# An MoE-style feed-forward kernel on one Trainium2 core: the last product of a tile placed behind y, its scaling behind the residual sum

## Chip, core and metric

The kernel runs on one core of a Trainium2 chip. The metric is device time in microseconds (us). All times below are of the kernel before the change.

## What is computed

Cut from the reference; x has 4 x 512 rows (tokens) of 512 numbers:

```python
def _layernorm(x, axis=-1, eps=1e-05):
    m = jnp.mean(x, axis=axis, keepdims=True)
    v = jnp.var(x, axis=axis, keepdims=True)
    return (x - m) / jnp.sqrt(v + eps)
...
    expert_ids = jnp.minimum(tid // tokens_per_expert, E - 1)
    for e in range(E):
        g = jax.nn.silu(jnp.einsum('bsd,fd->bsf', hidden_states, Wg[e]))
        u = jnp.einsum('bsd,fd->bsf', hidden_states, Wu[e])
        y = jnp.einsum('bsf,df->bsd', g * u, Wd[e])
        out = jnp.where((expert_ids == e)[..., None], y, out)
...
    bw = binarize_weight(weight)     # sign(weight) * mean |row of weight|
    return jnp.einsum('bsi,oi->bso', x, bw) + bias
...
x = x + _L0_xattn_ref(_layernorm(x, axis=-1), itok_BxS_13_99985, ctx_2048, ctx_2048, ctx_2048)
x = x + _L0_ffn_ref(_layernorm(x, axis=-1), L0_ffn_weight, L0_ffn_bias)
```

Wg, Wu and Wd are the same tensor, ctx_2048, with four experts of 512 x 512. So for each expert there are two products only: z = h ctx^T (g and u are both made of it) and y = (silu(z) z) ctx. The last product, called m here, is the normalized result times the signs of weight.

## The kernel before, in words

Rows are sorted by expert (gathered by an indirect DMA), which gives 16 tiles of 128 rows, and 19 items, since a tile in which an expert ends is worked on once for each of its experts. Item i goes through z and y; tile j then goes through m. An item's z and y are made from a rounded part (hi) and the rest (lo) of both factors, 12 matmuls of 512 columns each; m has 8 in float16.

The order is written by hand: each engine runs one function whose `body(i)` for i = 3 to 17 issues work of several items at once, and semaphores connect the engines. Every engine works off its own queue in order. LAG is 5, so body i handles the first layer of item i, and of the second layer the tiles i-6 to i-4:

- PE (`body` L910): z of item i (`product1` L844), m of tile i-6 (`product3_parts` L890, matmuls L900), y of item i-1 (`product2` L871), a transposition of gu of item i (L819). z needs the copy hT and the gate of the item before; y needs gT_hi, gT_lo and the residual sum of the item before; m needs the transposed parts of its tile.
- ACT (`body` L449): silu(i) L413, part_hi(i-5) L442, the copy into hT for item i+1 L427, norm1(i+2) L402, part1_hi(i+2) L421, gT_hi(i) L434, norm2(i-4) L447. In bodies 10 and 12 two sign tables are copied as well (L469).
- DVE (`body` L699): gate(i) L690, part_lo(i-5) L675, the scaling of m of tile i-6 (`scale_normed` L678, L684), part1_lo(i+2) L667, stats1(i+3) L641, the residual sum of item i-1 L655, stats2(i-4) L660 and L662, gT_lo(i) L647.
- POOL (`body` L360): the constants of norm1(i+2), which are a variance L310 and a power L313 giving rs1; `finish` (L337) of tile i-6, which adds the scaled m to the row (L344) and issues the scatter of the rows to DRAM (L349); then `constants2` (L326) of tile i-4 by the same two lines, giving rs2; then the bias of tile i-4 (L335).
- SP: the transposes by DMA of the second layer's parts (tile i-5, L265) and of the first layer's (item i+2, L257). From item 7 on h reaches PE by the latter: norm1, part1_hi (ACT), part1_lo (DVE), DMA transpose, copy into hT (ACT).

part_hi(i-4) in ACT's next body waits for rs2(i-4):

```python
                act.wait_ge(s_rs2, j + 1)
                act.wait_ge(s_h2, j + 1)
                a.activation(parts[j % 2][:, 0:D], h2[:], ACT.Identity, scale=rs2[:, j:j + 1]).then_inc(s_part_hi, 1)
```

and it stands in front of the copy into hT. POOL's body:

```python
                if has(i + 2, NI):
                    constants1(i + 2)
                if has(i - LAG - 1, NT):
                    finish(i - LAG - 1, half)
...
                if has(i - LAG + 1, NT):
                    constants2(i - LAG + 1)
                    add_bias(i - LAG + 1)
```

The functions that the change touches:

Of the kernel before, what the change touches and what calls it, by code (L numbers as in the profile page):

```python
# [29 lines left out]
NT = T // P  # L30
# [5 lines left out]
LAG = E + 1  # L36
# [6 lines left out]
def xattn_ffn(nc, x, token_ids, ctx_t, weight, weight_t, bias, out):  # L43
# [5 lines left out]
    with ctx:  # L49
# [146 lines left out]
        def tile_of(buf, j):  # L196
            return buf[:, bass.ds(j * D, D)]
# [13 lines left out]
        def h_hi(i):  # L211
            return h2T_hi if i == 1 else hT_hi

        def h_lo(i):
            return h2T_lo if i == 1 else hT_lo

        def has(j, n):

            return 0 <= j < n

        def at_least(eng, s, n):

            if n > 0:
                eng.wait_ge(s, n)

        def load(eng, table, j, top):

            return eng.value_load(table[0:1, bass.ds(j, 1)], min_val=0, max_val=top)
# [294 lines left out]
        def _(dve):  # L523
# [113 lines left out]
            def stats1(j, tile):  # L637

                if j < NT:
                    dve.wait_ge(s_rows[j], 16)  # L640
                v.bn_stats(bn1[:, j], tile_of(xs, tile)).then_inc(s_bn1, 1)  # L641
                dve.wait_ge(s_bn1, j + 1)
                v.bn_aggr(mv1[:, j], bn1[:, j]).then_inc(s_stats1, 1)

            def rest(lo, ps, hi, s_hi, s_lo, j):
                at_least(dve, s_hi, j + 1)
                v.tensor_tensor(lo[:], ps[:], hi[:].bitcast(f32), ALU.subtract).then_inc(s_lo, 1)  # L647

            def residual(j, tile, ps=ps_y):


                dve.wait_ge(s_h, min(j + E, NI))
                at_least(dve, s_x1, j)
                at_least(dve, s_y, j + 1)
                v.tensor_tensor(tile_of(xs, tile), ps[:], tile_of(xs, tile), ALU.add).then_inc(s_x1, 1)  # L655

            def stats2(j):

                dve.wait_ge(s_x1, j + E)
                v.bn_stats(bn2[:, j], tile_of(xs, j)).then_inc(s_bn2, 1)  # L660
                dve.wait_ge(s_bn2, j + 1)
                v.bn_aggr(mv2[:, j], bn2[:, j]).then_inc(s_stats2, 1)  # L662

            def make_part1_lo(j):

                dve.wait_ge(s_part1_hi, j - FIRST_BY_DMA + 1)
                v.scalar_tensor_tensor(parts1[:, D:], h[:], rs1[:, j:j + 1], parts1[:, 0:D],  # L667
                                       ALU.mult, ALU.subtract).then_inc(s_part1_lo, 1)

            def make_part_lo(j):  # L670

                if j >= 2:
                    dve.wait_ge(s_partsT[j % 2], 16 * (j // 2))
                dve.wait_ge(s_part_hi, j + 1)
                v.scalar_tensor_tensor(parts[j % 2][:, D:], h2[:], rs2[:, j:j + 1], parts[j % 2][:, 0:D],  # L675
                                       ALU.mult, ALU.subtract).then_inc(s_part_lo, 1)

            def scale_normed(j):  # L678

                if j == 0:  # L680
                    dve.wait_ge(s_alpha, 16)
                dve.wait_ge(s_m, j + 1)
                at_least(dve, s_out, j)
                v.tensor_tensor(scaled[:], ps_m[:], alpha2[:], ALU.mult).then_inc(s_scaled, 1)  # L684

            def gate(i):

                at_least(dve, s_silu, i + 1)
                at_least(dve, s_gT_ps, i)
                v.scalar_tensor_tensor(gu[:], z_bank(i)[:], z_scale(i), silu[:], ALU.mult, ALU.mult)\  # L690
                 .then_inc(s_gu, 1)
# [7 lines left out]
            def body(i):  # L699

                next_tile = load(dve, item_tile, i + 3, NT - 1) if has(i + 3, NI) else None
                prev_tile = load(dve, item_tile, i - 1, NT - 1) if has(i - 1, NI) else None
                if has(i, NI):
                    gate(i)
                if has(i - LAG, BY_DMA):
                    make_part_lo(i - LAG)
                if i + 1 < FIRST_BY_DMA:
                    rest(h_lo(i + 1), ps_hT, h_hi(i + 1), s_hT_hi, s_hT_lo, i + 1)
                if has(i - LAG - 1, NT):
                    scale_normed(i - LAG - 1)  # L710
                if FIRST_BY_DMA <= i + 2 < NI:
                    make_part1_lo(i + 2)
                if i in SIGNS:
                    dve.wait_ge(s_wt_raw, 16)
                    for k in SIGNS[i]:
                        v.tensor_scalar(half_sign16[:, k], wt_raw[:, k], 0.0, -0.5, ALU.is_lt, ALU.add)\
                         .then_inc(s_sign16, 1)
                if has(i + 3, NI):
                    stats1(i + 3, next_tile)
                if has(i - 1, NI):  # L720
                    residual(i - 1, prev_tile)
                if has(i - LAG + 1, NT):
                    stats2(i - LAG + 1)
                if has(i, NI):
                    rest(gT_lo, ps_gT, gT_hi, s_gT_hi, s_gT_lo, i)
# [29 lines left out]
            for i in range(3, LAST_ITEM):  # L755
                body(i)
# [41 lines left out]
        def _(pe):  # L798
# [23 lines left out]
            def transpose1(j):  # L822
                at_least(pe, s_h, j + 1)
                at_least(pe, s_hT_lo, j)
                transpose(ps_hT, lambda b: h[:, b * P:(b + 1) * P]).then_inc(s_hT_ps, 1)

            def by_hi(ps, hi, ct, expert, start=False, stop=False, cols=slice(0, D), prepared=None):

                for k in range(KD):
                    if prepared is not None:  # L830
                        pe.wait_ge(s_prep_lo, prep_no[prepared, k] + 1)
                    block = ct[:, bass.ds(expert * (KD * D) + k * D + cols.start, cols.stop - cols.start)]
                    last = t.matmul(ps[:, cols], hi[:, k * P:(k + 1) * P], block, start=(start and k == 0),  # L833
                                    stop=(stop and k == KD - 1))
                return last

            def by_lo(ps, lo, expert, stop=True, cols=slice(0, D)):
                for k in range(KD):
                    block = ct_hi[:, bass.ds(expert * (KD * D) + k * D + cols.start, cols.stop - cols.start)]
                    last = t.matmul(ps[:, cols], lo[:, k * P:(k + 1) * P], block, start=False,  # L840
                                    stop=(stop and k == KD - 1))
                return last
# [23 lines left out]
            def transpose_g(i):  # L866
                at_least(pe, s_gu, i + 1)
                at_least(pe, s_gT_lo, i)
                transpose(ps_gT, lambda b: gu[:, b * P:(b + 1) * P]).then_inc(s_gT_ps, 1)

            def product2(j, expert, between=None):  # L871
                pe.wait_ge(s_gT_hi, j + 1)
                at_least(pe, s_x1, j)
                by_hi(ps_y, gT_hi, ct_hi, expert, start=True)
                by_hi(ps_y, gT_hi, ct_lo, expert)
                if between is not None:
                    between()
                pe.wait_ge(s_gT_lo, j + 1)
                by_lo(ps_y, gT_lo, expert).then_inc(s_y, 1)
# [10 lines left out]
            def product3_parts(j, ps=ps_m):  # L890

                if j == 0:
                    pe.wait_ge(s_sign16, KD)
                pe.wait_ge(s_partsT[j % 2], 16 * (j // 2 + 1))
                if j < LAST_TILE - 1:
                    at_least(pe, s_scaled, j)
                for part in range(2):
                    for k in range(KD):
                        block = partsT[j % 2][:, part * D + k * P:part * D + (k + 1) * P]
                        last = t.matmul(ps[:], block, half_sign16[:, k], start=(part == 0 and k == 0),  # L900
                                        stop=(part == 1 and k == KD - 1))
                last.then_inc(s_m, 1)

            expert = {}

            def load_expert(i):

                expert[i] = load(pe, item_expert, i, E - 1)

            def body(i):  # L910

                product1(i, expert[i])
                if i + 1 < FIRST_BY_DMA:
                    transpose1(i + 1)
                if i > LAG + 1:
                    product3_parts(i - LAG - 1)
                product2(i - 1, expert[i - 1])
                if i == LAG + 1:
                    product3_parts(0)
                load_expert(i + 1)  # L920
                transpose_g(i)

# [68 lines left out]
```

## Time and profile before

| | |
|---|---|
| median of 3 runs | 174.14 us (174.04 to 174.74) |
| profiled execution | 174.51 us, of which its span is 172.8 |
| granted TensorE clock in it | 0.998 of 2.4 GHz |
| busy, share of the span | PE 93%, DVE 72%, POOL 62%, ACT 56% |
| DMA | 22.48 MB, 130 GB/s mean |

PE is TensorE's matmuls, DVE is VectorE, ACT is ScalarE, POOL is GpSimd, SP issues DMAs. The share of busy time is a mean over the whole program; a matmul's end is modelled, so neighbouring PE rows overlap by a little, and distances from start to start say more than durations.

### The profile page before, as it was taken

How to read it: one execution, taken by the hardware profiler on the slowest of the kernel's cores; microseconds unless marked ns; L12 is line 12 of the kernel's file. 1: busy time of each engine (PE TensorE's matmuls, PEld its weight loads, DVE VectorE, ACT ScalarE, POOL GpSimd, SP SyncE). 2: the span in 40 equal slices, each digit the busy share in tenths (PEclk: the TensorE clock that was granted, in tenths of full speed). 3: DMA queues.
4: the chain of work that ended last, by engine and by line, in shares of the span. 5: the costliest groups of instructions: out<-in, count | busy, mean ns of one | idle time of the engine just before them, and what ended most of it. 6: DMA issues, size and time to landing. Idle time of an engine off the chain costs nothing.

```text
span 172.8 us, 2860 instructions
## 1 busy us (share of the span) xinstructions
PE 161.1 (93%) x759; PEld 113.9 (66%) x759; DVE 123.5 (72%) x251; ACT 96.0 (56%) x151; POOL 107.7 (62%) x155
## 2 busy tenths in 40 slices
PE   4998999999999999999999999999999979999860
PEld 1435787878888668686776667666767666888450
DVE  3989888887958577777676577657685846748770
ACT  5364697746383837466564847393839365444300
POOL 5176678783062588586775657565859585655872
PEclk9999999999999999999999999999999999999999
DMA  3949999743008453535445244535363734313413
GB/s 81 398 132 272 380 393 391 255 127 70 4 2 160 80 127 65 121 61 121 79 107 133 51 77 107 107 79 96 86 124 81 137 85 123 61 64 58 123 73 115
DMA packets 35215, 22.48 MB, mean 130 GB/s; under 512 B 29824, under 2 KB 29824, under 8 KB 35200
## 3 DMA queue, kind: packets, MB, share of 16 engines
q1 hardware_dynamic: 32640, 13.91, 33.8%
q0 software_dynamic: 2560, 8.39, 15.0%
q8 instruction: 7, 0.11, 0.4%
q14 instruction: 8, 0.07, 0.2%
HBM read 11.02 MB, written 4.20 MB: 88 GB/s over the span
## 4 chain that ended last, share of the span: by engine, by line
PE 35%; DMA 23%; ACT 13%; DVE 13%; issue 8%; POOL 4%; ACTq 1%; POOLq 1%; DVEq 0%; SPq 0%
DMA raw<-raw 19%; PE ps_z L833 9%; PE ps_y L833 9%; PE ps_y L840 4%; PE ps_z L840 4%; DVE raw L667 4%; ACT raw L421 4%; ACT h L402 4%; ACT hT L427 2%; DMA xs<-in_x,token_of 2%; PE ps_m L900 2%; PE ps_hT L819 2%; PE ps_gT L819 2%; DVE bn L660 2%; DVE xs L655 2%
## 5 line engine op out<-in xcount | busy, mean ns | idle before, releaser
L447 ACT ACTIVATE h<-xs,mv 128x512 f32<-128x512 f32 x16 | 11.6, 723 | 39.1 <-DVE mv L662 36.2
L310 POOL TENSOR_SCALAR var<-mv 128x1 f32<-128x1 f32 x35 | 10.8, 310 | 35.8 <-DVE mv L662 31.9
L900 PE MATMUL ps_m<-raw 128*128 128x512 f16 x112 | 26.6, 380 | 0.0
L833 PE MATMUL ps_z<-ct_hi,hT 128*128 x72 | 21.3, 417 | 1.9 <-ACT hT L427 1.4
L344 POOL TENSOR_TENSOR out_rows<-xs,scaled 128x512 f32<-128x512 f32 x14 | 18.9, 1351 | 6.6 <-issue 4.6
L302 POOL DMA_INDIRECT xs<-in_x,token_of x16 | 17.1, 1066 | 9.3 <-DVE token_of L593 5.3
L313 POOL TENSOR_TENSOR rs<-var,minus_half 128x1 f32<-128x1 f32 x35 | 20.4, 583 | 2.9
L833 PE MATMUL ps_y<-ct_hi,gT_hi 128*128 x72 | 22.1, 429 | 0.2 <-issue 0.2
L840 PE MATMUL ps_y<-ct_hi,gT_lo 128*128 x72 | 19.9, 398 | 0.0
L833 PE MATMUL ps_z<-ct_lo,hT 128*128 x72 | 19.9, 396 | 0.0
L840 PE MATMUL ps_z<-ct_hi,hT 128*128 x72 | 19.8, 397 | 0.0
L833 PE MATMUL ps_y<-ct_lo,gT_hi 128*128 x72 | 19.6, 394 | 0.0
L667 DVE SCALAR_TENSOR_TENSOR raw<-h,rs,raw 128x512 f16<-128x512 f32 x12 | 9.9, 823 | 13.4 <-ACT raw L421 13.4
L335 POOL TENSOR_TENSOR xs<-xs,bias_bc 128x512 f32<-128x512 f32 x15 | 19.3, 1286 | 0.0
L900 PEld LDWEIGHTS ps_m<-raw 128*128 128x128 f16 x112 | 9.9, 98 | 13.3 <-issue 1.9
L349 POOL DMA_INDIRECT out_rows_dram<-out_rows,token_of x14 | 15.6, 1118 | 4.0 <-POOL out_rows L344 4.0
L690 DVE SCALAR_TENSOR_TENSOR gu<-ps_z,minus_in_unit,silu 128x512 f32<-128x512 f32 x12 | 9.0, 750 | 11.4 <-ACT silu L413 11.4
L833 PEld LDWEIGHTS ps_y<-ct_hi,gT_hi 128*128 128x128 f32 x72 | 13.2, 190 | 4.1 <-issue 0.6
L833 PEld LDWEIGHTS ps_z<-ct_hi,hT 128*128 128x128 f32 x72 | 12.3, 188 | 5.5 <-issue 4.0
L833 PEld LDWEIGHTS ps_z<-ct_lo,hT 128*128 128x128 f32 x72 | 13.5, 188 | 3.5 <-issue 0.4
L833 PEld LDWEIGHTS ps_y<-ct_lo,gT_hi 128*128 128x128 f32 x72 | 13.5, 188 | 3.2
L840 PEld LDWEIGHTS ps_z<-ct_hi,hT 128*128 128x128 f32 x72 | 13.4, 188 | 3.2
(151 smaller groups left out, 293.8 us busy)
## 6 DMA issues: line engine op xcount, KB each, us to landing
raw<-in_ctx_t SPq DMA_DIRECT2D x4, 1024.0 KB, 8.0
w_raw<-in_weight SPq DMA_DIRECT2D x1, 1024.0 KB, 13.1
wt_raw<-in_weight_t SPq DMA_DIRECT2D x1, 1024.0 KB, 16.7
raw<-raw SPq DMA_TRANSPOSE x27, 3.1
xs<-in_x,token_of POOLq DMA_INDIRECT x16, 4.8
bias_bc<-in_bias SPq DMA_DIRECT2D x1, 256.0 KB, 17.4
alpha<-alpha_dram SPq DMA_DIRECT2D x1, 256.0 KB, 4.5
out_rows_dram<-out_rows,token_of POOLq DMA_INDIRECT x14, 4.7
```

The lines of the kernel that those rows point to most:

```text
L302: pool.indirect_dma_start(out=xs[:, j * D:(j + 1) * D], out_offset=None, in_=x, in_offset=bass.IndirectOffsetOnAxis(ap=token_of[:, j:j + 1 ...
L310: g.tensor_scalar(var[:, j:j + 1], mv[:, j, 1:2], EPS, unit ** -2, ALU.add, ALU.mult)\
L313: g.tensor_tensor(rs[:, j:j + 1], var[:, j:j + 1], minus_half[:], ALU.pow).then_inc(s_rs, 1)
L335: g.tensor_tensor(tile_of(xs, j), tile_of(xs, j), bias_bc[:], ALU.add).then_inc(s_xb, 1)
L344: g.tensor_tensor(out_rows[half][:], tile_of(xs, j), scaled[:], ALU.add).then_inc(s_out, 1)
L349: pool.indirect_dma_start(out=out, out_offset=bass.IndirectOffsetOnAxis(ap=places, axis=0), in_=rows, in_offset=None).then_inc(s_scattered ...
L447: a.activation(h2[:], tile_of(xs, j), ACT.Identity, bias=mv2[:, j, 0:1], scale=-1.0).then_inc(s_h2, 1)
L667: v.scalar_tensor_tensor(parts1[:, D:], h[:], rs1[:, j:j + 1], parts1[:, 0:D], ALU.mult, ALU.subtract).then_inc(s_part1_lo, 1)
L690: v.scalar_tensor_tensor(gu[:], z_bank(i)[:], z_scale(i), silu[:], ALU.mult, ALU.mult)\
L833: last = t.matmul(ps[:, cols], hi[:, k * P:(k + 1) * P], block, start=(start and k == 0), stop=(stop and k == KD - 1))
L840: last = t.matmul(ps[:, cols], lo[:, k * P:(k + 1) * P], block, start=False, stop=(stop and k == KD - 1))
L900: last = t.matmul(ps[:], block, half_sign16[:, k], start=(part == 0 and k == 0), stop=(part == 1 and k == KD - 1))
```

## The change

PE issues m of tile i-6 behind y of item i-1, for all tiles that `body` handles (tile 0 stood there already). DVE scales that m behind the residual sum of item i-1, in front of stats2(i-4), instead of in front of part1_lo(i+2). ACT, POOL and SP keep their orders, and so do the beginning and the tail.

```diff
@@ -706,8 +706,6 @@
                     make_part_lo(i - LAG)
                 if i + 1 < FIRST_BY_DMA:
                     rest(h_lo(i + 1), ps_hT, h_hi(i + 1), s_hT_hi, s_hT_lo, i + 1)
-                if has(i - LAG - 1, NT):
-                    scale_normed(i - LAG - 1)
                 if FIRST_BY_DMA <= i + 2 < NI:
                     make_part1_lo(i + 2)
                 if i in SIGNS:
@@ -719,6 +717,8 @@
                     stats1(i + 3, next_tile)
                 if has(i - 1, NI):
                     residual(i - 1, prev_tile)
+                if has(i - LAG - 1, NT):
+                    scale_normed(i - LAG - 1)
                 if has(i - LAG + 1, NT):
                     stats2(i - LAG + 1)
                 if has(i, NI):
@@ -912,11 +912,9 @@
                 product1(i, expert[i])
                 if i + 1 < FIRST_BY_DMA:
                     transpose1(i + 1)
-                if i > LAG + 1:
+                product2(i - 1, expert[i - 1])
+                if has(i - LAG - 1, NT):
                     product3_parts(i - LAG - 1)
-                product2(i - 1, expert[i - 1])
-                if i == LAG + 1:
-                    product3_parts(0)
                 load_expert(i + 1)
                 transpose_g(i)
```

PE in one body of the middle (items 7 to 17), before. ps_z is z, ps_m is m, ps_y is y, ps_gT the transposition of gu:

```order
L840 MATMUL ps_z<-ct_hi,hT 128x512 x4
L900 MATMUL ps_m<-raw 128x512 x8
L833 MATMUL ps_y<-ct_hi,gT_hi 128x512 x4
L833 MATMUL ps_y<-ct_lo,gT_hi 128x512 x4
L840 MATMUL ps_y<-ct_hi,gT_lo 128x512 x4
L228 TENSOR_LOAD item_expert
L228 ISA x2
L819 MATMUL ps_gT<-ident,gu 128x128 x4
```

and now:

```order
L840 MATMUL ps_z<-ct_hi,hT 128x512 x4
L833 MATMUL ps_y<-ct_hi,gT_hi 128x512 x4
L833 MATMUL ps_y<-ct_lo,gT_hi 128x512 x4
L840 MATMUL ps_y<-ct_hi,gT_lo 128x512 x4
L900 MATMUL ps_m<-raw 128x512 x8
L228 TENSOR_LOAD item_expert
L228 ISA x2
L819 MATMUL ps_gT<-ident,gu 128x128 x4
```

The eight matmuls of m went behind the twelve of y and are still ahead of the transposition.

DVE in one body of the middle, before. gu is the gate, raw the parts (L675 part_lo, L667 part1_lo), scaled the scaling:

```order
L690 SCALAR_TENSOR_TENSOR gu<-ps_z,minus_in_unit,silu 128x512
L675 SCALAR_TENSOR_TENSOR raw<-h,rs,raw 128x512
L684 TENSOR_TENSOR scaled<-ps_m,alpha 128x512
L667 SCALAR_TENSOR_TENSOR raw<-h,rs,raw 128x512
L641 ISA
L641 BN_STATS bn<-xs 128x6
L643 BN_AGGR mv<-bn 128x2
L655 ISA
L655 TENSOR_TENSOR xs<-ps_y,xs 128x512
L660 BN_STATS bn<-xs 128x6
L662 BN_AGGR mv<-bn 128x2
L647 TENSOR_TENSOR gT_lo<-ps_gT,gT_hi 128x512
```

and now:

```order
L690 SCALAR_TENSOR_TENSOR gu<-ps_z,minus_in_unit,silu 128x512
L675 SCALAR_TENSOR_TENSOR raw<-h,rs,raw 128x512
L667 SCALAR_TENSOR_TENSOR raw<-h,rs,raw 128x512
L641 ISA
L641 BN_STATS bn<-xs 128x6
L643 BN_AGGR mv<-bn 128x2
L655 ISA
L655 TENSOR_TENSOR xs<-ps_y,xs 128x512
L684 TENSOR_TENSOR scaled<-ps_m,alpha 128x512
L660 BN_STATS bn<-xs 128x6
L662 BN_AGGR mv<-bn 128x2
L647 TENSOR_TENSOR gT_lo<-ps_gT,gT_hi 128x512
```

The scaling went behind part1_lo, stats1 and the residual sum, and stands in front of stats2 and gT_lo.

## Rows read from the trace of the kernel before

**Rows 1.** The page's first part, PE: busy us, share of the span, instructions.

```profile
PE 161.1 (93%) x759; PEld 113.9 (66%) x759; DVE 123.5 (72%) x251; ACT 96.0 (56%) x151; POOL 107.7 (62%) x155
```

**Rows 2.** Timeline, PE: start us, duration us, engine, line, operation, out<-in, count; two z products.

```profile
75.17 1.17 PE L833 MATMUL ps_z<-ct_hi,hT 128*128 x4
...
82.93 1.17 PE L833 MATMUL ps_z<-ct_hi,hT 128*128 x4
```

**Rows 3.** One line's instructions, L427, the copies into hT: number, durations, first and last.

```profile
L427 ACT ACTIVATE hT<-raw x12: 1043/1058/1062, 57.2 to 147.1; 128x1024 fp32r<-128x1024 f16 x12
```

**Rows 4.** The chain that ended last: start us, us, what; one transpose and its copy.

```profile
84.73 4.99 DMA raw<-raw
89.74 0.29 ACT hT L427
```

**Rows 5.** Timeline, ACT, 81 to 89 us, idle time and its releaser in brackets.

```profile
81.37 1.06 ACT L427 ACTIVATE hT<-raw 128x1024 fp32r<-128x1024 f16 x1 [0.23 <-DMA raw<-raw]
...
83.15 0.72 ACT L421 ACTIVATE raw<-h,rs 128x512 f16<-128x512 f32 x1
...
87.19 0.72 ACT L447 ACTIVATE h<-xs,mv 128x512 f32<-128x512 f32 x1 [2.83 <-DVE mv L662]
...
88.39 0.71 ACT L442 ACTIVATE raw<-h,rs 128x512 f16<-128x512 f32 x1
```

**Rows 6.** Timeline, DVE, the same item.

```profile
81.99 0.69 DVE L684 TENSOR_TENSOR scaled<-ps_m,alpha 128x512 f32<-128x512 f32 x1
83.91 0.75 DVE L667 SCALAR_TENSOR_TENSOR raw<-h,rs,raw 128x512 f16<-128x512 f32 x1 [1.23 <-ACT raw L421]
84.58 0.69 DVE L641 BATCH_NORM_STATS2 bn<-xs 128x6 f32 x1
...
85.52 0.69 DVE L655 TENSOR_TENSOR xs<-ps_y,xs 128x512 f32 x1
86.25 0.69 DVE L660 BATCH_NORM_STATS2 bn<-xs 128x6 f32<-128x512 f32 x1
...
89.29 0.74 DVE L675 SCALAR_TENSOR_TENSOR raw<-h,rs,raw 128x512 f16<-128x512 f32 x1
```

**Rows 7.** Timeline, POOL, the same item.

```profile
82.81 1.29 POOL L344 TENSOR_TENSOR out_rows<-xs,scaled 128x512 f32<-128x512 f32 x1
84.39 1.19 POOL L349 DMA_INDIRECT out_rows_dram<-out_rows,token_of  x1 [0.29 <-POOL out_rows L344]
87.26 0.19 POOL L310 TENSOR_SCALAR var<-mv 128x1 f32<-128x1 f32 x1 [1.68 <-DVE mv L662]
87.53 0.57 POOL L313 TENSOR_TENSOR rs<-var,minus_half 128x1 f32<-128x1 f32 x1
...
89.45 0.63 POOL L310 TENSOR_SCALAR var<-mv 128x1 f32<-128x1 f32 x1
90.16 0.55 POOL L313 TENSOR_TENSOR rs<-var,minus_half 128x1 f32<-128x1 f32 x1
```

**Rows 8.** Timeline, ACT, DVE and POOL, body 6 and the next hT copy.

```profile
58.96 0.72 ACT L421 ACTIVATE raw<-h,rs 128x512 f16<-128x512 f32 x1
...
59.56 0.69 DVE L684 TENSOR_TENSOR scaled<-ps_m,alpha 128x512 f32<-128x512 f32 x1 [1.56 <-PE ps_m L900]
...
60.34 1.73 POOL L344 TENSOR_TENSOR out_rows<-xs,scaled 128x512 f32<-128x512 f32 x1 [1.65 <-DVE scaled L684]
...
64.65 0.71 ACT L442 ACTIVATE raw<-h,rs 128x512 f16<-128x512 f32 x1
65.26 1.05 ACT L427 ACTIVATE hT<-raw 128x1024 fp32r<-128x1024 f16 x1
```

**Rows 9.** Timeline, POOL and ACT, behind body 17.

```profile
150.37 1.04 POOL L349 DMA_INDIRECT out_rows_dram<-out_rows,token_of  x1 [0.29 <-POOL out_rows L344]
...
152.41 0.72 ACT L442 ACTIVATE raw<-h,rs 128x512 f16<-128x512 f32 x1 [0.54 <-POOL rs L313]
```

**Rows 10.** Stretches: from:to, us, busy PE PEld DVE ACT POOL (count), granted clock, DMA share, GB/s.

```profile
140.00:149.00 9.00, 8.05 (x38) 5.66 (x36) 5.48 (x10) 5.74 (x8) 5.18 (x8) 1.00 0.38 87
```

## Prediction

> **What bounds the kernel now.** I read four things, in this order. The page's first part [rows 1] shows PE busy 93%, so PE looks like the bound. The timeline says how nearly: from one z product to the next where PE never waits, 75.17 to 82.93, it needs 7.76 us [rows 2]. The reader should hold that against the items' real pace. The copies into hT, one per item from item 7 on, number 12, the last at 147.1 [rows 3]; that of item 8 starts at 65.26 [rows 8]. Ten items in 81.9 us are 8.19 each, so PE has about 0.4 us per item to spare. The chain that ended last names what is nearly as slow: DMA raw<-raw, the transposes, of which one left at 84.73 and let the hT copy start at 89.74 [rows 4].
>
> So a loop runs beside PE: hT copy, norm1, part1_hi on ACT, part1_lo on DVE, transpose, next hT copy. In the item shown that is 81.37 to 89.74, 8.37 us [rows 4, 5]. DVE goes on in its own order: part1_lo 83.91, stats1 84.58, residual 85.52, stats2 86.25 [rows 6]; ACT waits 2.83 us for stats2 before norm2 at 87.19, then come silu, part_hi and hT [rows 5]. This ACT and DVE loop is a close second. The last view is POOL in the same item [rows 7]: the row add at 82.81, the scatter at 84.39 for 1.19, then **1.68 us idle** before the variance at 87.26, since stats2 is late. That idle time is all the room the output side has on POOL.
>
> **The change part by part.** PE: the product m of tile i-6 moves behind y of item i-1, 11 times (tiles 1 to 11; tile 0 stood there already). Eight matmuls are neither added nor taken away. It gives m's operands the length of a y product more to arrive, and asks for y's operands one m product earlier. DVE: the scaling of the same tile moves from before part1_lo to between residual and stats2, 12 times, 0.69 us each (the row at 81.99) [rows 6]. Nothing is added on ACT, POOL or SP; no DMA is issued in another order. But POOL's body is: rs1, then **finish** (add, scatter), then rs2, then the bias; and finish waits for the scaling.
>
> Gain one: in body 6 the scaling of tile 0 waited 1.56 us for m and held part1_lo until behind it [rows 8]. Now part1_lo can go at 58.96 + 0.76 = 59.72. Gain two: PE's small waits for m's operands vanish. On PE itself both are worth nothing as long as another loop is slower, and one becomes so.
>
> Cost: where does the scaling now stand, counted from the hT copy? By start-to-start distances: hT to part1_hi 1.78 with norm1 between them [rows 5], to part1_lo 0.76, to stats1 0.67, to residual 0.94, to the next DVE instruction 0.73 [rows 6]. That is **4.88 us after the hT copy**; today it is 0.62 (81.99 against 81.37). The scaling comes 4.3 us later, POOL has 1.7 us of room. From here POOL's order carries the lateness on: scaling to add 0.82 (81.99 to 82.81), add to scatter 1.58 [rows 6, 7], and scatter to part_hi 2.04. The last step shows in today's trace in one place, item 17: scatter 150.37, and ACT starts part_hi at 152.41 after waiting 0.54 for POOL's rs [rows 9]. Everything there is back to back: scatter, variance, power, part_hi. part_hi to hT is 0.61 (64.65 to 65.26) [rows 8]. So a loop closes over one item:
>
> 4.88 + 0.82 + 1.58 + 2.04 + 0.61 = **9.93 us**.
>
> There is a side branch. After rs2, POOL does the bias, then rs1 of the next tile, which part1_hi needs. Today rs2 ends at 88.10 (87.53 + 0.57) and rs1 at 90.71 (90.16 + 0.55) [rows 7], 2.61 later, and part1_hi would start 0.08 behind that (the hand-over from 87.45 to 87.53): 2.69. By ACT the same stretch takes 0.08 + 0.61 + 1.78 = 2.47. So the branch ends last by 0.22: 10.15. I take **10.1 per item**, between the two sums and near the branch's.
>
> What makes rs1 late in the row is the variance at 89.45, 0.63 instead of 0.19 [rows 7], under part_lo on DVE, 89.29 for 0.74 [rows 6]; both end near 90.05. The Trainium skill (SBUF — State Buffer, Who interferes with whom) has this as a lock: a DVE instruction with two SBUF inputs and a GpSimd one that reads SBUF exclude each other, and whichever comes second waits the whole of the first. The trace agrees with it here. In the new order, bias, then part_lo, then variance would by that rule queue up, and the sum would be about 0.9 us longer in all.
>
> Where the other waits go: DVE itself and the transposes are no longer last. The transpose loop needs 8.4 and is free at 10.1. PE works 7.76 of 10.1 and will stand about 2.3 us per item: before z for the hT copy, before y for the residual, and before y's last third for gT_lo, which now comes 0.7 behind its place in DVE's order. None of it counts while POOL's loop is longer. The two bodies in which ACT also copies signs (10 and 12) lose their surcharge, which hides in ACT's wait.
>
> Start: in body 6 the scaling stands at 59.72 + 0.67 + 0.94 + 0.73 = 62.06, and hT of item 8 at 62.06 + 0.82 + 1.58 + 2.04 + 0.61 = 67.11 against 65.26. Middle: nine items at 10.1 lead to hT of item 17 at 158.0. The next item has no stats1 (19 items are all there are), so 0.94 less than the ACT route: 9.0, and hT of item 18 starts at 167.0 against 147.1. That is **19.9 us later**. Tail: there part_hi of tile 13 comes 1.5 (the scaling) + 0.82 + 1.58 + 2.04 = 5.9 behind the hT copy, against 152.41 - 147.1 = 5.3; z of item 18 starts sooner behind its hT copy, as PE is no longer behind. I take the tail at nothing, since its next step, the residual of item 17, waited for y until about that point; bounds -1 and +1.
>
> Sum: the profiled execution took 174.51 (span 172.8); 174.5 + 19.9 = 194.4. The median of the runs is 0.37 lower, so **194.0**.
>
> Bounds of the unknown: the scatter took 1.04 and 1.19 [rows 7, 9], the add 1.29, but 1.73 at 60.34, where it met part1_lo [rows 7, 8]. In the new place it meets stats2 and gT_lo. Nearest row: 1.29. The upper bound, 0.44 more per item, is +4.0 over nine; if the branch never binds, 9.93 gives -1.5; if some steps overlap a little (ends are modelled), 9.7 gives -3.6. With the tail: 189.5 to 199.
>
> **The rivals.** *Only DVE's loop grows.* If POOL's finish could pass unnoticed, the loop norm1 to norm2 on ACT and DVE would take its time of today (4.88, then stats2 to norm2 0.94 from 86.25 to 87.19, norm2 to part_hi 1.20 from 87.19 to 88.39, part_hi to hT 0.61: 7.6) plus the scaling's 0.7: 8.3. Less 1.6 at the start, more 0.7 in the two bodies with sign copies, some 3 us in all: 177. For it: DVE's row is plain. Against it: POOL's queue is in order, and the 0.54 us wait in item 17 is the very mechanism.
>
> *Faster.* The place is the pair of waits that the move takes away: 1.56 us at m of tile 0, and small ones in front of m. If the items then keep 8.19 us, the time is 172.5. It decides if the scaling, add and scatter still end before stats2, that is if DVE reaches the scaling less than 1.7 us later than today. The distances say 4.3, so I hold it for unlikely.
>
> *POOL's loop is longer still.* If add and part_lo are held up each time, or the scatter's descriptors take longer beside DVE, 10.7 per item: 174.1 + 1.85 + 9 x 10.7 + 9.5 - 81.9 = about 200.
>
> *TensorE's clock falls.* PE will stand 23% of the time. The granted clock is 1.00, the level of 2.4 GHz, also in the stretch from 140 to 149, where PE stood 0.95 of 9 us [rows 10], and no row of the middle shows the level of 1.2. The work of 7.76 us would double to 15.5 and bound the item: about 245.
>
> *The change is not what it says.* The order on each engine shows that it is.
>
> **How the numbers follow.** Forecast 0.82; a longer POOL loop 0.08; DVE alone 0.05; faster 0.02; clock 0.01; no effect 0.02. A measurement of this kernel tells about 0.5% from no change. All cases but two are slower: faster 0.03, same 0.03, slower 0.94. The range 189.5 to 199 holds the forecast with its bounds.
>
> **What would show it.** Right: hT copies 10.1 us apart; POOL's idle before the variance gone (no wait for stats2 in items 7 to 16), and ACT instead waiting some 1.6 us per item for POOL's rs before part_hi (ready at 4.88 + 0.69 + 0.94 + 1.20 = 7.7, released at 9.3); PE waiting for the hT copy, near 1 us per item, and its share near 84% (161.1 of 192.7); the row add 0.8 behind a scaling that stands between residual and stats2; the 1.56 us wait of the scaling gone. The clock stays at 1.0. Wrong: hT copies 8.2 to 8.4 apart, POOL still idle before the variance; or add and scatter much off 1.3 and 1.1.

## The result, and the profile after

The changed kernel takes **192.7 us** in the median (192.63 to 192.9, 4 runs) against 174.09 (173.55 to 174.74, 4 runs): ratio 1.108, 95% interval 1.105 to 1.110. The profiled execution took 192.63 with a span of 190.9, at a granted clock of 0.994. The forecast was 194.0, and 194.4 for the profiled execution.

The page's first part, for [rows 1], shows the same work with more room around it:

```profile
PE 164.2 (86%) x759; PEld 112.4 (59%) x759; DVE 124.1 (65%) x251; ACT 96.2 (50%) x151; POOL 105.4 (55%) x155
```

The copies into hT, for [rows 3], are as many and end 17.8 us later; the view of this line lists no wait for a transpose in front of any of them:

```profile
L427 ACT ACTIVATE hT<-raw x12: 1039/1040/1052, 56.8 to 164.9; 128x1024 fp32r<-128x1024 f16 x12
```

Next, one item in the timeline of the kernel after, ACT first, for [rows 5]:

```profile
76.82 1.04 ACT L427 ACTIVATE hT<-raw 128x1024 fp32r<-128x1024 f16 x1
...
78.67 0.72 ACT L421 ACTIVATE raw<-h,rs 128x512 f16<-128x512 f32 x1 [0.20 <-POOL rs L313]
...
83.19 0.72 ACT L447 ACTIVATE h<-xs,mv 128x512 f32<-128x512 f32 x1 [3.30 <-DVE mv L662]
...
86.08 0.72 ACT L442 ACTIVATE raw<-h,rs 128x512 f16<-128x512 f32 x1 [1.60 <-POOL rs L313]
86.71 1.04 ACT L427 ACTIVATE hT<-raw 128x1024 fp32r<-128x1024 f16 x1
```

DVE in the same item, for [rows 6]:

```profile
79.43 0.75 DVE L667 SCALAR_TENSOR_TENSOR raw<-h,rs,raw 128x512 f16<-128x512 f32 x1 [1.52 <-ACT raw L421]
80.10 0.69 DVE L641 BATCH_NORM_STATS2 bn<-xs 128x6 f32 x1
...
81.04 0.69 DVE L655 TENSOR_TENSOR xs<-ps_y,xs 128x512 f32 x1
81.65 0.68 DVE L684 TENSOR_TENSOR scaled<-ps_m,alpha 128x512 f32<-128x512 f32 x1
82.25 0.68 DVE L660 BATCH_NORM_STATS2 bn<-xs 128x6 f32<-128x512 f32 x1
```

And POOL, for [rows 7]:

```profile
82.47 1.30 POOL L344 TENSOR_TENSOR out_rows<-xs,scaled 128x512 f32<-128x512 f32 x1 [3.87 <-issue]
84.05 1.04 POOL L349 DMA_INDIRECT out_rows_dram<-out_rows,token_of  x1 [0.29 <-POOL out_rows L344]
85.17 0.18 POOL L310 TENSOR_SCALAR var<-mv 128x1 f32<-128x1 f32 x1
85.43 0.57 POOL L313 TENSOR_TENSOR rs<-var,minus_half 128x1 f32<-128x1 f32 x1
```

The idle time has changed its place in POOL's queue: 3.87 us stand in front of the row add, and none in front of the variance, where 1.68 stood before. ("issue" is what the view says when it finds no releaser; the scaling had started 0.82 before the add, as in the kernel before.) The loop can be read off: scaling 81.65, add 82.47, scatter 84.05, ACT's part_hi 86.08 after 1.60 us of waiting for POOL, next hT copy 86.71. From 76.82 that is 9.89 us, and so it goes on: 86.71, 96.60, 106.50, 116.39, 126.28, 136.16, 146.06, 155.96.

From the list of waits of the kernel after, who waited for whom, total us, times, longest:

```profile
ACT raw L442 <- POOL rs L313: 16.7, 11, 2.2
...
PE ps_z L833 <- ACT hT L427: 8.0, 11, 0.8
PE ps_y L833 <- DVE xs L655: 7.4, 9, 0.8
```

The chain on this page's fourth part covers only some 12% of the span, so it isn't used here; the repeated distances are the evidence.

### The profile page after: what moved, and what is told of

Read it like the earlier page. It is cut to its first block and busy times, and to the rows that moved or that the text cites. A ratio compares the mean times of both kernels' runs of the same rounds, so it can differ in the third digit from the quotient of the medians.

```text
span 190.9 us, 2860 instructions
## 1 busy us (share of the span) xinstructions
PE 164.2 (86%) x759; PEld 112.4 (59%) x759; DVE 124.1 (65%) x251; ACT 96.2 (50%) x151; POOL 105.4 (55%) x155
## 5 line engine op out<-in xcount | busy, mean ns | idle before, releaser
L833 PE MATMUL ps_y<-ct_hi,gT_hi 128*128 x72 | 20.8, 410 | 7.6 <-DVE xs L655 7.4
L675 DVE SCALAR_TENSOR_TENSOR raw<-h,rs,raw 128x512 f16<-128x512 f32 x15 | 13.1, 876 | 19.2 <-ACT raw L442 19.2
L313 POOL TENSOR_TENSOR rs<-var,minus_half 128x1 f32<-128x1 f32 x35 | 19.9, 570 | 2.9
L833 PEld LDWEIGHTS ps_y<-ct_hi,gT_hi 128*128 128x128 f32 x72 | 12.4, 188 | 14.0 <-issue 11.9
L840 PE MATMUL ps_y<-ct_hi,gT_lo 128*128 x72 | 20.5, 405 | 0.0
L667 DVE SCALAR_TENSOR_TENSOR raw<-h,rs,raw 128x512 f16<-128x512 f32 x12 | 9.0, 752 | 17.2 <-ACT raw L421 17.2
L833 PEld LDWEIGHTS ps_z<-ct_hi,hT 128*128 128x128 f32 x72 | 12.3, 188 | 12.8 <-issue 11.4
L442 ACT ACTIVATE raw<-h,rs 128x512 f16<-128x512 f32 x15 | 10.8, 721 | 17.8 <-POOL rs L313 16.7
L349 POOL DMA_INDIRECT out_rows_dram<-out_rows,token_of x14 | 14.6, 1040 | 4.0 <-POOL out_rows L344 4.0
```

Source lines behind the costliest of these rows:

```text
L313: g.tensor_tensor(rs[:, j:j + 1], var[:, j:j + 1], minus_half[:], ALU.pow).then_inc(s_rs, 1)
L349: pool.indirect_dma_start(out=out, out_offset=bass.IndirectOffsetOnAxis(ap=places, axis=0), in_=rows, in_offset=None).then_inc(s_scattered ...
```

## The experiments

Each run is told as an edit against the kernel before or the changed one. "Item" is the distance between two hT copies in the middle. Where PE itself is the slowest, the hT copies can run ahead of it; there the distance between two z products on PE is given too.

**The two moves apart.** First PE's move alone:

```diff
-                if i > LAG + 1:
-                    product3_parts(i - LAG - 1)
                 product2(i - 1, expert[i - 1])
-                if i == LAG + 1:
-                    product3_parts(0)
+                if has(i - LAG - 1, NT):
+                    product3_parts(i - LAG - 1)
```

> The change on PE alone: m of tile i-6 behind y of item i-1, the scaling on DVE at its old place in front of part1_lo. My theory (the time is lost because the scaling, moved on DVE, carries POOL's add and scatter past stats2): no change, 173.5 to 175. m then ends about 90.8 in the item shown, the scaling can start there and end by 91.5, and part1_lo is not due before 92.28. Rival (the order on PE costs, by y asking for gT_lo and the residual earlier): 177 or more, with PE waiting in front of y and hT copies more than 8.4 us apart.

Measured: 174.88 us, ratio 1.005 (1.003 to 1.007), within what was expected, though a shade slower rather than equal. Its hT copies are 7.86 us apart where nothing else interferes, **less** than before, and that of item 18 starts at 146.49 instead of 147.1; the two items with sign copies and one behind each still take 8.2 to 8.9. The rest is 1.0 us longer (173.2 - 146.5 = 26.7 against 25.7). In its tail ACT waits for POOL behind a late scaling (timeline of this run, DVE and ACT):

```profile
148.81 0.69 DVE L684 TENSOR_TENSOR scaled<-ps_m,alpha 128x512 f32<-128x512 f32 x1 [1.22 <-PE ps_m L900]
...
153.25 0.72 ACT L442 ACTIVATE raw<-h,rs 128x512 f16<-128x512 f32 x1 [1.45 <-POOL rs L313]
```

Before, this part_hi stood at 152.41 [rows 9]. So PE's move helps the middle a little (the z product of item 18 starts at 148.97 instead of 149.42) and costs a little at the end.

Then DVE's move alone (`scale_normed` behind `residual`, PE as before):

> The change on DVE alone: the scaling behind the residual sum, m on PE at its old place in front of y. My theory: the whole loss is here, 191.5 to 193.5, hT copies 9.9 us apart, ACT waiting about 1.6 us per item for POOL's rs. Rival (it takes both moves together, or PE's part is a good share): clearly less, 176 to 190.

Measured: 193.36 us, 1.113 (1.107 to 1.118): the whole loss. Item 9.88, ACT waiting 1.52 to 1.58 us for POOL's rs in the items without sign copies. One wait was not expected. PE stands in front of m, since the bank it writes is read late by the scaling of the tile before (timeline of this run, PE):

```profile
83.40 1.89 PE L900 MATMUL ps_m<-raw 128*128 128x512 f16 x8 [1.44 <-DVE scaled L684]
```

In all PE waits 13.9 us there, and it costs next to nothing, because POOL's loop is the longer one; with both moves this wait is gone.

**Does the loop close through POOL?** Both moves stay, and only POOL's finish goes one body later:

```diff
-                if has(i - LAG - 1, NT):
-                    finish(i - LAG - 1, half)
+                if has(i - LAG - 2, NT):
+                    finish(i - LAG - 2, 1 - half)
...
+            finish(LAST_TILE - 4, 1)
             constants2(LAST_TILE - 1)
```

> Both moves as in the change, and POOL's finish (add and scatter) issued one body later, so that it no longer stands between the scaling and rs2 of the same body. DVE's order is that of the change. My theory (the loop closes through POOL's add and scatter): the loss nearly vanishes, 175.5 to 178, since only the 0.6 us of the scaling in DVE's own loop are left, and 0.6 more in the two bodies with sign copies. Rival (the scaling's place on DVE costs by itself, POOL's queue does not matter): stays at 190 to 193.

Measured: 176.96 us, 1.017 (1.013 to 1.022). Item 8.24 where nothing else interferes, 9.2 to 9.3 in the two with sign copies. DVE's order is that of the change and 16 of 19 us are gone, so the scaling's place on DVE costs by what POOL has queued behind it, and by itself some 3 us. (The edit also moves the scatter to 0.3 us in front of the transpose, where transposes land late; see the last section.)

**Is it a loop, so that the place counts microsecond by microsecond?** The scaling of the changed kernel was put in two earlier places:

```diff
                 if has(i + 3, NI):
                     stats1(i + 3, next_tile)
+                if has(i - LAG - 1, NT):
+                    scale_normed(i - LAG - 1)
                 if has(i - 1, NI):
                     residual(i - 1, prev_tile)
-                if has(i - LAG - 1, NT):
-                    scale_normed(i - LAG - 1)
```

> As the change, but the scaling on DVE behind stats1, ahead of the residual sum. The scaling then starts 1.86 + 0.76 + 0.67 = 3.29 us (behind part1_lo) plus 0.94, about 4.2 us behind the hT copy instead of 4.84 in the change. My theory (a loop: place of the scaling, plus 0.81 + 1.59 + 2.03 + 0.63): 9.3 us per item and 184 to 187 in all. Rival (a fixed cost of moving the scaling behind part1_lo, such as DVE's own order): the same 192 to 193.

Measured: 184.33 us, 1.058 (1.055 to 1.062). And directly behind part1_lo:

> As the change, but the scaling on DVE directly behind part1_lo, ahead of stats1: it starts about 3.2 us behind the hT copy. My theory (one line through all places: item = place + 5.06, and never less than DVE's own loop of 8.1, the transposes' 8.0 to 8.4, and 9.2 in the two bodies with sign copies): 8.3 us for eight items and 9.2 for two, 176 to 179. Rival (the residual sum or stats2 behind the scaling is what counts): as the run with the scaling behind stats1, 184.

Measured: 178.27 us, 1.025 (1.023 to 1.027). The distances fall on one line, item = place of the scaling behind the hT copy + 5.03 to 5.07:

| scaling stands | place, us | item, us | difference | median |
|---|---|---|---|---|
| behind part1_lo | 85.35 - 82.05 = 3.30 | 8.37 | 5.07 | 178.3 |
| behind stats1 | 88.97 - 84.86 = 4.11 | 9.14 | 5.03 | 184.3 |
| behind the residual (the change) | 81.65 - 76.82 = 4.83 | 9.89 | 5.06 | 192.7 |

In the first of them the two items with sign copies still take 9.36; in the change they take 9.89 like all others, so that surcharge hides as forecast.

The three rows are not equally strong. The timelines of the two runs, behind stats1 first, show whether ACT's part_hi waits for POOL's rs:

```profile
88.97 0.67 DVE L684 TENSOR_TENSOR scaled<-ps_m,alpha 128x512 f32<-128x512 f32 x1
...
93.37 0.72 ACT L442 ACTIVATE raw<-h,rs 128x512 f16<-128x512 f32 x1 [0.86 <-POOL rs L313]
```

```profile
85.35 0.69 DVE L684 TENSOR_TENSOR scaled<-ps_m,alpha 128x512 f32<-128x512 f32 x1
...
89.79 0.72 ACT L442 ACTIVATE raw<-h,rs 128x512 f16<-128x512 f32 x1
```

The wait for rs is 1.6 us in the change, 0.86 behind stats1 and nothing behind part1_lo. There the loop of ACT and DVE alone ends at the same moment: its distances (hT copy to norm2 6.52, norm2 to silu 0.63, silu to part_hi 0.56 in the run with finish a body later, part_hi to hT copy 0.63) make 8.34 of the 8.37. So the two later places show POOL's loop, and the earliest one shows where it stops being the longer one.

**The row add taken down to a quarter.** It writes 128 of 512 columns, and the others stay zero in the output, by two fills of out_rows that are added at the start:

```diff
-                g.tensor_tensor(out_rows[half][:], tile_of(xs, j), scaled[:], ALU.add).then_inc(s_out, 1)
+                g.tensor_tensor(out_rows[half][:, 0:P], tile_of(xs, j)[:, 0:P], scaled[:, 0:P], ALU.add).then_inc(s_out, 1)
```

> The change, with the row add on POOL over 128 of 512 columns (the other columns of the output are left at zero; two fills of out_rows at the start are added, which POOL does while it waits for the sort). My theory: the add lies in the loop, so each of nine items gets shorter by what the add does, some 0.8 us, 185 to 187 in all. Rival (POOL's add is hidden, the loop closes elsewhere): 192 to 193.

Measured: 183.99 us, 1.058 (1.057 to 1.060). The add fell from 1.30 to 0.46, 0.84 us, and the item from 9.89 to 9.05, the same 0.84. The total went down a little more than I had expected. By the two profiles, the eleven distances from the hT copy of item 7 to that of item 18 lose 9.2 us together (0.7 to 0.9 each), the tail loses 0.8 (25.2 against 26.0), and the first hT copy comes 1.1 later (57.85 against 56.77). The same edit in the kernel before:

> The same short row add in the kernel before. My theory: there the add is covered by POOL's wait for stats2, so the time stays within 1% of 174.1, 172.5 to 175.5. Rival (a shorter add is worth its length anywhere): 168 or less.

Measured: 171.92 us, 0.989 (0.988 to 0.991). This missed what I had expected: the add was **not** quite free there. The hT copies stand 7.63 us apart instead of 7.96 to 8.4 (8.66 instead of 8.7 with sign copies), and ACT doesn't wait for a transpose in the middle. 7.63 is the length that the prediction had for the loop of ACT and DVE (7.6). PE can't follow that: its z products start 7.76 us apart, the pace of [rows 2], and the last one at 146.77 instead of 149.42, which is the whole difference between the two profiles. POOL's wait for stats2 covered the add, but the scatter behind it left at another moment; see the last section.

**Finish one body later in the kernel before.**

> The kernel before with POOL's finish issued one body later. My theory: finish was covered by POOL's wait for stats2, so nothing changes but the first body, 173.5 to 175. Rival (the room on POOL was partly on the path of the kernel before too): 172 or less.

Measured: 179.13 us, 1.029 (1.028 to 1.031), a miss in the other direction. The buffer `scaled` is single. With finish a body later, the next scaling must wait until POOL has added the last one (timeline of this run, DVE):

```profile
85.98 0.69 DVE L685 TENSOR_TENSOR scaled<-ps_m,alpha 128x512 f32<-128x512 f32 x1 [2.04 <-POOL out_rows L344]
86.58 0.74 DVE L668 SCALAR_TENSOR_TENSOR raw<-h,rs,raw 128x512 f16<-128x512 f32 x1
```

and part1_lo stands behind it in DVE's queue: item 8.69. In the changed kernel the same edit is harmless, as there the scaling comes 2 us after that add (87.06 against 85.03). So this run doesn't test what it was made for, but it says the same in another way: what stands in front of part1_lo must not wait.

**A version better than both.** ACT waits for stats2 in front of norm2 in all of its bodies (2.83 us in [rows 5]), while its sign copies in bodies 10 and 12 stand behind norm2, in the loop. First they alone are moved, in the kernel before:

```diff
+                if i in SIGNS_TAIL:
+                    act.wait_ge(s_sign16, KD)
...
                 if has(i - LAG + 1, NT):
                     norm2(i - LAG + 1)
...
-                if i in SIGNS_TAIL:
-                    act.wait_ge(s_sign16, KD)
...
```

> The kernel before with ACT's sign copies of bodies 10 and 12 in front of norm2 instead of behind it, where ACT waits 2.8 us for stats2 anyway. Theory: the two long items (8.7 us) come down to the others' 8.0 to 8.4, about 1 us in all, 173.1 (ratio 0.994). Rival (PE or the transposes set those items too): 174.1.

Measured: 172.3 us, 0.991 (0.989 to 0.994), about 0.6 us more gained than expected. Of the two long distances (8.72 and 8.69) only the first came down as expected, to 7.68; the second is 8.48, and a later one fell from 8.11 to 7.64. Then with PE's move up to body 16:

```diff
-                if i > LAG + 1:
+                early = i > LAG + 1 and i >= LAST_ITEM - 1
+                if early:
                     product3_parts(i - LAG - 1)
                 product2(i - 1, expert[i - 1])
-                if i == LAG + 1:
-                    product3_parts(0)
+                if has(i - LAG - 1, NT) and not early:
+                    product3_parts(i - LAG - 1)
```

> m behind y on PE up to body 16, in front of y in body 17 as before; the scaling at its old place; sign copies in front of norm2. Theory: with PE's order of the change alone the scatter leaves 1.4 us behind the transpose, which then lands in 3.0 us, and ordinary items took 7.86 us; without sign copies in ACT's loop all ten items take that, so the hT copy of item 18 starts near 145 instead of 147.1, and with body 17 as before the tail does not grow: 171.5 to 172.5 (ratio 0.987). Rival (PE's order is worth nothing by itself): as the run with sign copies alone, 173.

Measured: **171.3 us, 0.985 (0.982 to 0.987)**. From item 8 to item 17 the hT copies stand 7.86 us apart, and the last starts at 143.81. No wait of PE is listed between 65 and 136 us, and its z products start 7.86 apart too: now PE is the slowest, and with m behind y it needs 7.86 us where it needed 7.76 with m in front of y. And with bodies 16 and 17 both in the old order:

> As the run before this one, but bodies 16 and 17 both with m in front of y. ACT waited 0.59 us for POOL's rs in body 16 of the run with PE's order alone. Theory: that wait goes, 171.3 to 172.3, at most 0.5 us better than with body 17 alone. Rival: the scatter and the transpose of item 18 collide again, and nothing is won.

Measured: 171.48 us, 0.986 (0.983 to 0.988): no difference that can be told. The wait of 0.59 us for rs is gone, and the last item takes 8.18 instead of 7.62 with a longest transpose of 4.6 us instead of 3.3, so both halves of the expectation came about. Neither counts: PE reaches the z product of item 18 at 146.13 and 146.28 in the two runs, after its hT copy has ended.

## Why the prediction was right, and which of its terms were off

- **The mechanism.** A loop through hT copy, part1_lo, the scaling, POOL's add and scatter, rs2, part_hi and back. Shown by the distances after, by the two moves apart, by the line of places, by the shortened add, and by finish put elsewhere. The rival in which only DVE's loop grows is refuted by the same runs. Its time, 177, is near what came out once finish was taken out of the loop (176.96), but that is luck: its own terms (eight items of 8.3, two of 9.0, 1.6 less at the start, against 81.9) add up to 175.0. In that run the ten distances were 2.4 longer than before, as those terms say, and the start was 0.4 later (65.66) instead of 1.6 earlier.
- **The length of the item**: 10.1 forecast, 9.89 measured. The direct sum was 9.93, the one with the side branch 10.15. Two terms were mis-sized. The residual sum to the next DVE instruction is 0.61, not 0.73 (0.73 was the distance to a stats instruction; a scaling follows closer). The side branch does end last, but by less: rs2 ends at 95.89 and rs1 at 98.38 in a later item, 2.49 apart instead of 2.61, and ACT waits 0.20 us for it at part1_hi: hT copy to part1_hi is 1.85 where the branch was to make it 2.00 and ACT alone 1.78. Nine items make 1.9 us of the difference to 194.4.
- **Start**: hT of item 8 at 67.11 forecast, 66.98 measured. Part of this closeness is luck. In body 6 part1_lo stood 0.35 earlier than reckoned (59.37 against 59.72, behind an hT copy that was 0.40 earlier), and the residual sum came 1.30 behind stats1 instead of 0.94, after 0.40 us of idle time that the sum did not have. **End of the middle**: item 18 at 167.0 forecast, 164.90 measured. **Tail**: taken at nothing, by an argument that no run tested; it is 26.0 long against 25.7, so +0.3, within the bounds.
- **The side effects.** ACT's wait for rs: 1.6 per item forecast, 1.55 to 1.61 measured, and 0.56 in the two items in which sign copies fill the rest. PE's waits: near 1 us for the hT copy forecast, 0.7 measured; before y 0.8. These two are 1.5 of the 2.3 forecast per item, and the third one forecast, of y's last third for gT_lo, is in no list of PE's waits (its weight loads wait 0.2 us at the most). PE's share 86% instead of 84%. The add stayed at 1.30 in its new place, as by the nearest row. The wait of 1.56 us in body 6 is gone: part1_lo starts at 59.37 instead of 60.17, and the hT copy still comes later, as said. The clock stayed.
- **Where a sentence holds less far than it sounds**: that PE's gains are "worth nothing" is so in the changed kernel, where POOL's loop is the longer one. PE's move alone shortens the ten distances by 0.8 us, and kept to the bodies in which it helps, together with the sign copies, it makes the better version: 1.0 us less than the sign copies alone. The 8.4 us of "the transpose loop" was no fixed length either: transposes land sooner when the scatter is elsewhere.
- **Where a limit was too tight**: the prediction let the scaling come less than 1.7 us later before it costs, by POOL's idle time. The line of places gives more: place + 5.06 reaches today's 8.19 only at 3.13 us behind the hT copy, 2.5 us later than today. With PE's move alone the scaling did stand 2.17 behind the hT copy (83.34 against 81.17), 1.55 later than before, with items of 7.86.
- **The lock on SBUF.** By the rule of the Trainium skill (SBUF — State Buffer, Who interferes with whom), that whichever of the two instructions comes second waits for the whole of the first, the prediction estimated an item some 0.1 longer than 10.1. After, the variance behind the bias takes 0.52 instead of 0.63 and ends at 97.74, near part_lo's end at 97.70, so they still look tied together as the rule has it; but part_lo, which started at 96.80 during the bias add of 95.87 to 97.14, took 0.90 and was not held for that add's whole rest plus its own 0.74. The rule points at the right pair here. By the recorded ends the wait was some 0.2 us shorter than the whole; whether such an add still reads in the last part of its record, no run here shows.

## What to carry to other kernels

An instruction that looks cheap on its own engine is priced by what another engine's in-order queue has waiting behind its result: here 0.7 us of DVE, moved 4.2 us later, cost 1.7 us in every item because POOL's variance stood behind the row add. To price a move, close the loop over one item from start-to-start distances, across queues, and compare its length with the loops that bound now; the idle time in front of the next instruction of the waiting queue (1.68 us) is a first, cautious limit for a move, and the loop's length gives the real one (2.5 us here). Put one-off work where an engine already waits each round: the sign copies in front of norm2 were worth 1.6 us.

## What the runs showed of the hardware that was not expected

A DMA transpose of the first layer's parts on SP's queue takes 3.0 us from issue to landing in these runs, and about 4.5 when POOL's scatter leaves 0.3 us ahead of it. By the runs (starts in one item, medians over twelve transposes):

| kernel | scatter starts against the transpose | landing, median |
|---|---|---|
| before | 84.39 against 84.73, 0.3 ahead | 4.6 |
| the change, finish a body later | 85.33 against 85.65, 0.3 ahead | 4.5 |
| before, short add | 84.31 against 85.23, 0.9 ahead | 3.4 |
| before, finish a body later | 86.16 against 87.39, 1.2 ahead | 3.1 |
| PE's move alone | 86.12 against 84.75, 1.4 behind | 3.0 |
| the change | 84.05 against 80.25, 3.8 behind | 3.0 |

The line of the transposes in the kernel before and after, as the view of one line (L257) ends, in this order:

```profile
DMA to landing us min/median/max: 3.0/4.6/5.6
```

```profile
DMA to landing us min/median/max: 3.0/3.0/3.9
```

The scatter's own landing goes the same way, 4.7 us before and 2.8 after. This fits the 1.1% that the shortened add gained in the kernel before: its scatter left 0.6 us sooner against the transpose, and the hT copies no longer waited for one. What in the DMA system makes the two slow each other was not tested by a run of its own; the table shows only that it goes with their distance in time.
